# Graph attention layer: edge tiles on another DMA queue, value and weight splits on other engines, a reordered end

## The chip, the cores and the metric

One core of a Trainium2 chip. The metric is the device time of one execution in microseconds, lower is better; the median of several runs counts.

## The reference

1354 nodes with 256 features, 8 heads, one matrix `adj` that serves as both encodings. What is computed:

```python
q = (x @ Wq).reshape(h, n, d); k = (x @ Wk).reshape(h, n, d); v = (x @ Wv).reshape(h, n, d)
a = jnp.einsum('hnd,hmd->hnm', q, k) * d ** -0.5 + adj + adj
a = jnp.where(adj == 0.0, -1000000.0, a)
a = jnp.where(adj == 0.0, 0.0, jax.nn.softmax(a, axis=-1))
out = jnp.einsum('hnm,hmd->hnd', a, v).transpose(1, 0, 2).reshape(n, h * d)
x = layernorm(x + out @ Wout)
```

All of it is fp32. The plain reshape cuts heads out of rows, not out of columns, so each projection goes through DRAM in another layout.

## The kernel before, in words

**Three products for one.** Every fp32 operand is split in two: a high part, rounded to the matmul's fp32r type, and a low part, the difference. A product is three matmuls (`TERMS`): high by high, high by low, low by high. Each split costs one instruction for the high part and one subtraction for the low one, and the engines share these.

**The first stage** transposes x, projects queries and keys (L956 to L973), and spills them to DRAM. `adj` is loaded in 11 row tiles, masked on VectorE and stored as "edge" tiles in DRAM (`escr`). Values are projected in 44 pieces (`values`, L975), evacuated by ScalarE (`evacuate`, L599), stored by SyncE; 8 ahead, the rest in the first five steps of the second stage (`V_BEHIND`).

**The second stage** has 88 steps i, one for head h = i // 11 and row tile t = i % 11. In step i:

- TensorE: `scores(i)` (L993, 18 matmuls into three PSUM banks), at some steps `project` (L1032, 12 matmuls) of an older group, then part of `attend` (L1008). Attention lags: row tiles are gathered in five groups per head (2, 2, 2, 2 and 3 tiles; g = 5h + j), and `attended(i)` says which group and which of the 11 key tiles step i attends to. The wide fifth group of head h - 1 is attended in steps 3 and 4 of head h, group 5h in steps 5 and 6.
- VectorE: `bias` (L760: scores, edge tile and floor to `prob`), `turn_blocks` of the step before (L782: 32x32 block transpose), `denominator` (L773), `low` (L794: low part of the turned probabilities), `product_low` (L809), `add` (L815).
- ScalarE: `exp` (L618), `normalise` (L626), `high` (L632), `product_high` (L641), `values_high` (L649), key splits in step 10.
- GpSimd: `split_q(i + 2)` (L482, two instructions), in steps 4 and 5 `split_v` (L500), in step 5 `split_wo` (L506, three instructions), at even steps `shuffle_last` (L524): eight DMAs, half of the shuffle that turns a group's transposed blocks into the layout of `attend`.
- SyncE: it issues the rest in order (L406 to L443): the edge tile of step i + 3 once `bias(i)` is done, the other half of each shuffle (`shuffle`, L386) once the group is turned and its buffer free, and the loads of the next head's keys, values, queries and output weights.

Waits are semaphore counts written by hand, and each engine runs its instructions in the order of its block. In step 2 `low(5h - 1, 0)` needs the wide group's shuffle, in step 5 `low(5h, 1)` follows `denominator(5)`. The first head differs: in step 4 (`V_SOON`) the value splits of head 0 and the first `high` and `low` come together.

**The end** (L693 to L714, L865 to L938, L1070 to L1108): the last groups are attended, the sums of all heads turned back to rows by `rows_back` in six lots (`LOTS`), x is added (`residual`), and each row tile is normalised (`statistics`, `deviation`, `finish`). For row tiles 8 to 10, which need the last group, `last_low` makes the low part of the attended product in three column parts and `project_rows` multiplies rows by weights directly:

```python
            finish(0, 0, LAST_TILES[0])
            for b in range(3):
                last_low(b)
            for b in range(3):
                last_residual(b)
                statistics(LAST_TILES[b:b + 1], len(LOTS) + b + 1)
            for b in range(3):
                finish(b + 1, LAST_TILES[b], LAST_TILES[b] + 1)
```

Of the kernel before, what the change touches and what calls it, by code (L numbers as in the profile page):

```python
# [78 lines left out]
def program(nc, x, adj, wq, wk, wv, wout, y):  # L79
# [108 lines left out]
    with ExitStack() as ctx:  # L188
# [10 lines left out]
        LOTS = ((0, 1), (8, 9), (10,), (2, 3), (4, 5), (6, 7))  # L199
# [22 lines left out]
        e_loaded = [sem(f"e_loaded{b}") for b in range(EDGES)]  # L222
        e_stored = [sem(f"e_stored{b}") for b in range(EDGES)]
# [13 lines left out]
        pt_hi, pt_lo, av_done = sem("pt_hi"), sem("pt_lo"), sem("av_done")  # L237
# [3 lines left out]
        z_normed, stored = sem("z_normed"), sem("stored")  # L241
# [43 lines left out]
        def edge_buf(i):  # L285

            b = (i + EDGES - 1) % EDGES
            return b, E_IN[b] + 16 * (i // EDGES)
# [24 lines left out]
        def _(sp):  # L313
# [131 lines left out]
            for t in range(TILES):  # L445
                rows = min(P, N - t * P)
                sp.wait_ge(z_normed, t + 1)
                sp.dma_start(y[t * P:t * P + rows, :], z[0:rows, t, :]).then_inc(stored, 16)
# [3 lines left out]
        def _(pool):  # L452
# [47 lines left out]
            def split_v(h, half):  # L500
                k0, k1 = HALVES[half]
                pool.wait_ge(v_hi, 2 * h + half + 1)
                nc.gpsimd.tensor_tensor(v2[1][:, k0:k1, :], vraw[:, k0:k1, :], v2[0][:, k0:k1, :].bitcast(FP32),
                                        ALU.subtract).then_inc(v_lo, 1)

            def split_wo(h):  # L506
                pool.wait_ge(wo_loaded, 16 * (h + 1))
                if h > 0:
                    pool.wait_ge(y_done, GROUPS * h)
                for c in range(DC):  # L510
                    nc.gpsimd.tensor_tensor(wo2[0][:, c, :], wo_raw[:, c, :],
                                            zeros[:, :, :].rearrange("p c n -> p (c n)"), ALU.add).then_inc(wo_hi, 1)
                pool.wait_ge(wo_hi, DC * (h + 1))
                nc.gpsimd.tensor_tensor(wo2[1][:, :, :], wo_raw[:, :, :], wo2[0][:, :, :].bitcast(FP32),
                                        ALU.subtract).then_inc(wo_ready, 1)

# [25 lines left out]

            for i in range(H * TILES):
# [18 lines left out]
            shuffle_last(GROUPS * H - 1)  # L562

        @block.scalar
        def _(act):
# [91 lines left out]

            for i in range(H * TILES):
# [28 lines left out]
                normalise(i)  # L687
                if t in (4, 6, 8) and begun(i) >= 0:
# [16 lines left out]
            high(g, 0)  # L705
            end_high(0)
# [4 lines left out]
            deviation(0, LAST_TILES[0])  # L711
            product_high(g)
# [4 lines left out]
        def _(dve):  # L717
# [42 lines left out]
            def bias(i):  # L760
                t, b = i % TILES, i % 2
                e, landed = edge_buf(i)
                dve.wait_ge(e_loaded[e], landed)
# [38 lines left out]
            def values_low(half):  # L802

                k0, k1 = HALVES[half]
                dve.wait_ge(v_hi, half + 1)
                nc.vector.tensor_tensor(v2[1][:, k0:k1, :], vraw[:, k0:k1, :], v2[0][:, k0:k1, :].bitcast(FP32),
                                        ALU.subtract).then_inc(v_lo, 1)

# [21 lines left out]
            for i in range(H * TILES):  # L830
# [5 lines left out]
                if V_SOON <= i < END:  # L836
                    turn_blocks(i - 1)
                if i == V_SOON:
                    values_low(0)
                    low(0, 0)  # L840
                if i == V_SOON + 1:
                    values_low(1)
# [7 lines left out]
                if i < V_SOON - 1:  # L850
                    turn_blocks(i)
                if (t == 0 or t % 2 == 1 and t >= 3) and begun(i) >= 0:
                    low(begun(i), 1)
# [17 lines left out]
            def last_low(b):  # L871
                n0 = b * P
                n1 = min(n0 + P, COLS[-1])
                dve.wait_ge(o_hi, GROUPS * H)
                nc.vector.tensor_tensor(o2[1][:, :, n0:n1], o_ps[:, :, n0:n1], o2[0][:, :, n0:n1].bitcast(FP32),
# [29 lines left out]
            def finish(n, t0, t1):  # L905
                dve.wait_ge(std_done, n + 1)
                nc.vector.reciprocal(rstd[:, t0:t1], std[:, t0:t1]).then_inc(rstd_done, 1)
                dve.wait_ge(rstd_done, n + 1)
                for t in range(t0, t1):
                    rows = min(P, N - t * P)  # L910
                    nc.vector.tensor_scalar(z[0:rows, t, :], z[0:rows, t, :], mv[0:rows, t, 0:1],  # L911
# [213 lines left out]
```

## Time and profile before

| what | value |
|---|---|
| median of 3 runs (lowest, highest) | 947.01 us (946.74, 947.1) |
| the profiled execution's own time | 946.91 us |
| its span, first to last instruction | 945.1 us |
| mean granted TensorE clock | 0.995 of 2.4 GHz |
| busy: TensorE, VectorE, ScalarE, GpSimd | 97%, 67%, 55%, 44% |

A matmul row's time is that of one pipelined instruction, so matmuls overlap and the distance between starts tells the rate. "[x <-E name Lnnn]" behind a row is the idle time before it and what ended it. DMA-issuing instructions on SyncE and GpSimd show the issue; the landing is told apart. "Share" of DMA is the mean busy share of 16 engines.

### The profile page before, as it was taken

What the parts mean: (1) busy time and instruction counts of PE and PEld (TensorE: products, weight loads), DVE (VectorE), ACT (ScalarE), POOL (GpSimd) and SP (SyncE); (2) the same over time, 40 slices, a digit from 0 to 9 for tenths busy, and PEclk for the clock granted to TensorE, in tenths of its full rate; (3) what the DMA queues carried; (4) which work ended last, traced back from release to release, by engine and by line L of the source; (5) the groups of instructions that cost most, each with busy time, mean ns of one, the idle gap of its engine ahead of it and who ended that gap; (6) DMA issues with size and microseconds to landing.
All of it is one profiled execution on the core that took longest, in us unless ns stands there. A gap on an engine that the chain in (4) does not pass through costs nothing.

```text
span 945.1 us, 14703 instructions
## 1 busy us (share of the span) xinstructions
PE 918.7 (97%) x5605; PEld 842.0 (89%) x5605; DVE 629.7 (67%) x832; ACT 518.3 (55%) x595; POOL 417.8 (44%) x553
## 2 busy tenths in 40 slices
PE   6999999998999999999999999999999999999996
PEld 6999988877989999999999999999999999999986
DVE  5634241128677877786778677777778776868767
ACT  4333354447556656655675566466556646656551
POOL 0001011036444844594467356636654675448520
PEclk9999999999999999999999999999999999999998
DMA  8699997775989697979777978798878978895951
GB/s 299 240 376 364 352 363 255 255 211 143 285 209 254 149 264 186 250 158 261 201 229 166 273 201 219 192 274 175 229 208 220 200 232 233 187 228 123 224 92 59
DMA packets 176701, 213.59 MB, mean 226 GB/s; under 512 B 124248, under 2 KB 145286, under 8 KB 174584
## 3 DMA queue, kind: packets, MB, share of 16 engines
q1 hardware_dynamic: 161784, 184.02, 66.4%
q0 software_dynamic: 14848, 28.64, 16.2%
q8 instruction: 44, 0.72, 0.3%
q14 instruction: 25, 0.20, 0.1%
HBM read 110.70 MB, written 42.29 MB: 162 GB/s over the span
## 4 chain that ended last, share of the span: by engine, by line
PE 81%; DVE 8%; ACT 4%; issue 3%; DMA 3%; POOL 0%; SPq 0%; DVEq 0%; ACTq 0%
PE ps L1027 30%; PE ps L1004 28%; PE ps L970 13%; PE ps L984 6%; PE ps L1040 4%; DVE pt_lo L799 4%; DVE den L777 2%; DMA qraw<-q_spill 2%; ACT pt_hi L639 1%; ACT prob L621 1%; DMA land<-in_wk 1%; ACT o_hi L647 0%; PE ps L1089 0%; DVE z L911 0%; ACT eabs L623 0%
## 5 line engine op out<-in xcount | busy, mean ns | idle before, releaser
L1027 PE MATMUL ps<-pt_hi,v_hi 128*128 128x256 f32 (+3 forms) x880 | 255.4, 290 | 6.6 <-DVE pt_lo L799 6.6
L1027 PE MATMUL ps<-pt_hi,v_lo 128*128 128x256 f32 (+3 forms) x880 | 254.0, 289 | 0.0
L1027 PE MATMUL ps<-pt_lo,v_hi 128*128 128x256 f32 (+3 forms) x880 | 253.8, 288 | 0.0
L540 POOL DMA_DIRECT2D pt_lo<-turned x320 | 197.8, 626 | 85.5 <-PE ps L1027 54.8
L621 ACT ACTIVATE prob<-prob,nmin 128x1354 f32<-128x1354 f32 x88 | 125.8, 1429 | 189.2 <-DVE nmin L769 188.4
L1004 PE MATMUL ps<-k_hi,q_hi 128*128 128x512 f32 x528 | 195.0, 369 | 2.0 <-POOL q_lo L498 2.0
L1004 PE MATMUL ps<-k_lo,q_hi 128*128 128x512 f32 x528 | 195.0, 369 | 0.0
L1004 PE MATMUL ps<-k_hi,q_lo 128*128 128x512 f32 x528 | 193.9, 367 | 0.0
L495 POOL TENSOR_TENSOR q_hi<-qraw,zeros 128x256 fp32r<-128x256 f32 x88 | 71.2, 809 | 251.4 <-PE ps L1004 212.5
L1027 PEld LDWEIGHTS ps<-pt_hi,v_hi 128*128 128x128 f32 (+1 forms) x880 | 166.8, 190 | 10.0 <-issue 10.0
L1027 PEld LDWEIGHTS ps<-pt_lo,v_hi 128*128 128x128 f32 (+1 forms) x880 | 166.8, 190 | 0.0
L1027 PEld LDWEIGHTS ps<-pt_hi,v_lo 128*128 128x128 f32 (+1 forms) x880 | 166.6, 189 | 0.0
L629 ACT ACTIVATE prob<-prob,rden 128x1354 f32<-128x1354 f32 x88 | 125.5, 1426 | 55.3 <-DVE rden L780 54.5
L799 DVE TENSOR_TENSOR pt_lo<-pt_lo,pt_hi 128x1280 fp32r<-128x1280 f32 (+1 forms) x80 | 140.2, 1752 | 21.7 <-ACT pt_hi L639 21.7
L791 DVE STREAM_TRANSPOSE turned<-prob 128x1376 f32<-128x1376 f32 x87 | 139.7, 1606 | 6.5 <-ACT prob L629 6.5
L769 DVE CUSTOM_DVE_ANT_0 prob<-ps,edge,floor 128x1354 f32<-128x1354 f32 x88 | 143.2, 1627 | 0.1
L639 ACT ACTIVATE pt_hi<-pt_lo 128x1280 fp32r<-128x1280 f32 (+1 forms) x80 | 115.1, 1438 | 8.9 <-DMA pt_lo<-turned 8.9
L1004 PEld LDWEIGHTS ps<-k_hi,q_hi 128*128 128x128 f32 x528 | 99.5, 189 | 18.8 <-POOL q_lo L498 2.2
L1004 PEld LDWEIGHTS ps<-k_lo,q_hi 128*128 128x128 f32 x528 | 99.4, 188 | 15.9
L1004 PEld LDWEIGHTS ps<-k_hi,q_lo 128*128 128x128 f32 x528 | 99.3, 188 | 15.7
L765 DVE MEMSET gate<- 128x1 f32 x88 | 5.2, 59 | 154.7 <-PE ps L1004 154.7
L587 ACT ACTIVATE out_buf<-ps 128x1808 f32<-128x1808 f32 x24 | 40.4, 1685 | 79.6 <-PE ps L970 79.6
(96 smaller groups left out, 1259.0 us busy)
## 6 DMA issues: line engine op xcount, KB each, us to landing
edge<-e_spill SPq DMA_DIRECT2D x85, 677.0 KB, 6.2
pt_lo<-turned SPq DMA_DIRECT2D x192, 88.0 KB, 4.9
pt_lo<-turned POOLq DMA_DIRECT2D x192, 88.0 KB, 4.4
kraw<-k_spill SPq DMA_DIRECT2D x8, 1354.0 KB, 8.2
qraw<-q_spill SPq DMA_DIRECT2D x8, 1354.0 KB, 12.1
v_spill<-v_out SPq DMA_DIRECT2D x40, 256.0 KB, 3.6
vraw<-v_spill SPq DMA_DIRECT2D x8, 1280.0 KB
e_spill<-edge SPq DMA_DIRECT2D x11, 677.0 KB, 9.3
```

What stands on the lines that cost most here:

```text
L495: nc.gpsimd.tensor_tensor(hi, src, zeros[:, :, :].rearrange("p c (a w) -> p c a w", a=4), ALU.add).then_inc(q_hi, 1)
L540: pool.dma_start(dst[SQ * q:SQ * q + SQ, 0:nb, a * WIDE[j]:a * WIDE[j] + w], src[SQ * a:SQ * a + SQ, q:BLOCKS:4, 0:w]).then_inc(moved_last ...
L621: nc.scalar.activation(prob[b][:, 0:N], prob[b][:, 0:N], ACT.Exp, bias=nmin[:, b:b + 1], scale=-1.0, accum_out=dsum[:, b:b + 1]).then_inc( ...
L629: nc.scalar.activation(prob[b][:, 0:N], prob[b][:, 0:N], ACT.Copy, scale=rden[:, b:b + 1]).then_inc(normed, 1)
L639: nc.scalar.activation(pt_hi_t[:, k0:k1, 0:c], pt_lo_of(g)[:, k0:k1, 0:c].bitcast(FP32), ACT.Copy).then_inc(pt_hi, 1)
L769: nc.vector.tensor_tensor_reduce(out=prob[b][:, 0:N], in0=score, in1=edge[e][:, :], scale=2.0, scalar=floor[:, t:t + 1], op0=ALU.add, op1= ...
L791: nc.vector.transpose(dst[:, :, SQ * s:SQ * s + SQ], prob[i % 2][:, :].rearrange("p (b w) -> p b w", w=SQ)).then_inc(blocked, 1)
L799: nc.vector.tensor_tensor(p, p.bitcast(FP32), pt_hi_t[:, k0:k1, 0:c].bitcast(FP32), ALU.subtract).then_inc(pt_lo, 1)
L970: last = nc.tensor.matmul(sets[s][:, c, 0:WIN], w2[m][a][:, k, col:col + P], xt2[b][:, k, part * STEP:part * STEP + WIN], start=k == 0 and ...
L984: last = nc.tensor.matmul(ps[0:rows, bank * BANK:(bank + 1) * BANK], xt2[a][:, k, t * P:t * P + rows], wv2[b][:, k, c * BANK:(c + 1) * BAN ...
L1004: last = nc.tensor.matmul(score[:, n0:n1], q2[i % 2][a][:, dc, :], k2[b][:, dc, n0:n1], start=n == 0, stop=n == 5)
L1027: last = nc.tensor.matmul(o_ps[:, d, 0:c], v2[a][0:rows, k, d * P:(d + 1) * P], p, start=k == 0 and n == 0, stop=k == TILES - 1 and n == 2)
```

## The change

Edge loads of the second stage go from SyncE to GpSimd, with semaphores of their own. The low parts of values and weights go from GpSimd to VectorE, the high part of the weights to ScalarE. Key loads of head 1 start at step 2. In the first head the order of a few instructions changes. At the end, the lots of rows change their order, the last attended product is finished in two halves (d = 0, 1), and GpSimd scales row tiles 0 to 7. The core of the diff:

```diff
-        LOTS = ((0, 1), (8, 9), (10,), (2, 3), (4, 5), (6, 7))
+        LOTS = ((0, 1), (2, 3), (8, 9), (10,), (4, 5), (6, 7))
...
         @block.sync
-            for b in range(EDGES):
-                sp.wait_ge(e_stored[b], 16 * len(range(b, TILES, EDGES)))
             for i in range(H * TILES):
-                if i + EDGES < H * TILES:
-                    b, _ = edge_buf(i + EDGES)
-                    sp.wait_ge(biased, i + 1)
-                    sp.dma_start(edge[b][:, :], escr[(i + EDGES) % TILES, :, :]).then_inc(e_loaded[b], 16)
...
-                    if t == (5 if h == 0 else 1):
+                    if t == (2 if h == 0 else 1):
                         sp.wait_ge(k_lo, 3 * (h + 1))
                         sp.dma_start(kraw[:, :, :], kscr[:, :, (h + 1) * N:(h + 2) * N]).then_inc(k_loaded, 16)
...
         @block.gpsimd
                 if i + 2 < H * TILES:
                     split_q(i + 2)
-                if t in (4, 5) and h > 0:
-                    split_v(h, t - 4)
-                if t == 5:
-                    split_wo(h)
+                if i + EDGES < H * TILES:
+                    b, _ = edge_buf(i + EDGES)
+                    pool.wait_ge(biased, i + 1)
+                    pool.dma_start(edge[b][:, :], escr[(i + EDGES) % TILES, :, :]).then_inc(e_again[b], 16)
                 if t % 2 == 0 and t < TILES - 1 and GROUPS * h + t // 2 > 0:
                     shuffle_last(GROUPS * h + t // 2 - 1)
...
             shuffle_last(GROUPS * H - 1)
+            for n, tiles in enumerate((range(4), range(4, LAST_TILES[0]))):
+                pool.wait_ge(rstd_done, n + 1)
+                for t in tiles:
+                    nc.gpsimd.tensor_scalar(z[:, t, :], z[:, t, :], mv[:, t, 0:1], rstd[:, t:t + 1],
+                                            ALU.subtract, ALU.mult).then_inc(z_normed, 1)
...
         @block.scalar
+            def wout_high(h):
+                act.wait_ge(wo_loaded, 16 * (h + 1))
+                if h == 0:
+                    spilled_all(act)
+                else:
+                    act.wait_ge(y_done, GROUPS * h)
+                nc.scalar.activation(wo2[0][:, :, :], wo_raw[:, :, :], ACT.Copy).then_inc(wo_hi, 1)
...
                 if i == V_SOON:
+                    values_high(0, 0)
                     for n in behind[1:]:
                         evacuate(n)
                     behind = ()
-                    values_high(0, 0)
                     high(0, 0)
...
                 normalise(i)
+                if t == (2 if h == 0 else 5):
+                    wout_high(h)
...
+            deviation(0, 4)
             end_high(0)
...
-            deviation(0, LAST_TILES[0])
-            product_high(g)
+            last_high(0)
+            deviation(4, LAST_TILES[0])
+            last_high(1)
...
         @block.vector
-                if V_SOON <= i < END:
+                if V_SOON <= i < END and i != V_SOON + 1:
                     turn_blocks(i - 1)
...
                 if i == V_SOON + 1:
-                    values_low(1)
+                    values_low(0, 1)
+                    low(0, 1)
+                    turn_blocks(i - 1)
...
+                if i == 2:
+                    wout_low(0)
...
+                if t in (3, 4) and h > 0:
+                    values_low(h, t - 3)
+                if t == 6 and h > 0:
+                    wout_low(h)
...
             statistics(LOTS[0], 1)
+            residual(1)
+            statistics(LOTS[1], 2)
             low(g, 0)
             end_low(0)
-            residual(1)
+            inverse(0, 0, 4)
             product_low(g - 1)
...
-            finish(0, 0, LAST_TILES[0])
-            for b in range(3):
-                last_low(b)
+            last_low(0, 0, COLS[-1])
+            inverse(1, 4, LAST_TILES[0])
+            last_low(1, 0, P)
+            last_low(1, P, COLS[-1])
...
         @block.tensor
-                        pe.wait_ge(v_free, V_PIECES)
+                        pe.wait_ge(v_free, V_PIECES - 2)
...
-            attend(g, HALVES[1][0], TILES)
-            for b in range(3):
-                project_rows(b)
+            attend_last(g)
+            for d in range(DC):
+                for b in range(3):
+                    project_rows(b, d)
```

`attend_last` is the second half of `attend` with the halves d outside and a semaphore behind each; `last_high(d)`, `last_low(d, n0, n1)` and `project_rows(b, d)` do one half of what `product_high`, `last_low(b)` and `project_rows(b)` did. `inverse` is the reciprocal out of `finish`. `project(0)` now waits for the two value pieces that `attend` no longer waits for.

## Rows read from the trace of the kernel before

**Rows 1.** Engines of the page: busy us (share of the span) xinstructions

```profile
PE 918.7 (97%) x5605; PEld 842.0 (89%) x5605; DVE 629.7 (67%) x832; ACT 518.3 (55%) x595; POOL 417.8 (44%) x553
```

**Rows 2.** Waits of TensorE, whole run: engine, line, waited for: us, times, longest us

```profile
PE ps L1027 <- DVE pt_lo L799: 6.6, 16, 2.1
...
PE ps L1004 <- POOL q_lo L498: 2.0, 1, 2.0
PE ps L1089 <- DVE o_lo L875: 1.8, 1, 1.8
```

**Rows 3.** Waits of TensorE from 290 to 895 us

```profile
PE ps L1027 <- DVE pt_lo L799: 3.2, 14, 0.3
```

**Rows 4.** Timeline of VectorE, step 5 of a head: start us, us, instruction

```profile
499.25 3.27 DVE L777 SCALAR_TENSOR_TENSOR den<-eabs,nabs,dsum 128x1 f32<-128x1 f32 x1 [0.32 <-ACT eabs L623]
...
502.64 2.18 DVE L799 TENSOR_TENSOR pt_lo<-pt_lo,pt_hi 128x1536 fp32r<-128x1536 f32 x1
```

**Rows 5.** Timeline of GpSimd, the same step

```profile
499.01 3.50 POOL L503 TENSOR_TENSOR v_lo<-vraw,v_hi 128x1536 fp32r<-128x1536 f32 x1
```

**Rows 6.** One line each, L777 and L799: duration ns min/median/max, first and last start

```profile
L777 DVE SCALAR_TENSOR_TENSOR den<-eabs,nabs,dsum x88: 197/220/3271, 152.8 to 905.9; 128x1 f32<-128x1 f32 x88
...
L799 DVE TENSOR_TENSOR pt_lo<-pt_lo,pt_hi x80: 1471/1739/2849, 217.3 to 921.2; 128x1280 fp32r<-128x1280 f32 x32, 128x1536 fp32r<-128x1536 f32 x32, 128x1650 fp32r<-128x1650 f32 x8, 128x1980 fp32r<-128x1980 f32 x8
```

**Rows 7.** Costliest groups of the page: busy us, mean ns, idle before and releaser

```profile
L765 DVE MEMSET gate<- 128x1 f32 x88 | 5.2, 59 | 154.7 <-PE ps L1004 154.7
```

**Rows 8.** Timeline of VectorE, first head, step 5

```profile
219.14 1.63 DVE L769 CUSTOM_DVE_ANT_0 prob<-ps,edge,floor 128x1354 f32<-128x1354 f32 x1
...
225.60 2.85 DVE L799 TENSOR_TENSOR pt_lo<-pt_lo,pt_hi 128x1536 fp32r<-128x1536 f32 x1
```

**Rows 9.** Timeline of ScalarE, first head, step 5

```profile
221.15 1.47 ACT L639 ACTIVATE pt_hi<-pt_lo 128x1536 fp32r<-128x1536 f32 x1
```

**Rows 10.** Windows: us, engines' busy us (xinstructions), granted clock, DMA share, GB/s

```profile
230.00:232.00 2.00, 2.00 (x12) 2.00 (x11) 1.68 (x3) 1.96 (x4) 0.00 (x0) 0.53 0.13 51
...
456.00:460.00 4.00, 4.00 (x36) 4.00 (x35) 3.68 (x6) 3.63 (x5) 1.97 (x3) 1.00 0.01 4
...
484.00:488.00 4.00, 4.00 (x25) 3.74 (x24) 1.77 (x3) 0.25 (x1) 1.41 (x2) 1.00 0.96 389
```

**Rows 11.** The chain that ended last, in order of time: start us, us, what

```profile
228.59 5.97 PE ps L1027 x36
...
249.43 18.43 DMA qraw<-q_spill
...
340.12 4.27 PE ps L1027 x36
...
934.94 3.93 PE ps L1089 x18
```

**Rows 12.** One line, L540, GpSimd's shuffle issues: duration ns min/median/max

```profile
L540 POOL DMA_DIRECT2D pt_lo<-turned x320: 608/627/772, 197.1 to 907.2; - x160
```

**Rows 13.** Timeline of GpSimd, change of heads, steps 0 and 1

```profile
459.85 4.94 POOL L540 DMA_DIRECT2D pt_lo<-turned  x8 [1.96 <-DVE turned L791]
464.80 0.74 POOL L495 TENSOR_TENSOR q_hi<-qraw,zeros 128x256 fp32r<-128x256 f32 x1
```

**Rows 14.** One line, L401: SyncE's last shuffle issue of a wide group

```profile
L401 SPq DMA_DIRECT2D pt_lo<-turned x1: 1449/1449/1449, 466.7 to 466.7; - x1
...
DMA to landing us min/median/max: 5.7/5.7/5.7
```

**Rows 15.** Timeline of ScalarE, step 2 of a head

```profile
474.32 1.57 ACT L639 ACTIVATE pt_hi<-pt_lo 128x1650 fp32r<-128x1650 f32 x1
```

**Rows 16.** Timeline of VectorE, the end

```profile
931.88 2.67 DVE L911 TENSOR_SCALAR z<-z,mv,rstd 128x256 f32<-128x256 f32 x8
...
936.57 0.43 DVE L894 TENSOR_TENSOR z<-ps,z 128x256 f32<-128x256 f32 x1 [1.13 <-PE ps L1089]
...
941.11 0.41 DVE L911 TENSOR_SCALAR z<-z,mv,rstd 74x256 f32<-74x256 f32 x1
```

More of the change, by code:

```diff
@@ L222, in program @@
         e_loaded = [sem(f"e_loaded{b}") for b in range(EDGES)]
+        e_again = [sem(f"e_again{b}") for b in range(EDGES)]
         e_stored = [sem(f"e_stored{b}") for b in range(EDGES)]
@@ L541, in shuffle_last @@
                                        src[SQ * a:SQ * a + SQ, q:BLOCKS:4, 0:w]).then_inc(moved_last[g % 2], 16)
+            for b in range(EDGES):
+                pool.wait_ge(e_stored[b], 16 * len(range(b, TILES, EDGES)))
             for i in range(H * TILES):
@@ L762, in bias @@
                 e, landed = edge_buf(i)
-                dve.wait_ge(e_loaded[e], landed)
+                if i >= EDGES:
+                    dve.wait_ge(e_again[e], landed)
                 dve.wait_ge(scored, i + 1)
@@ L800, in low, with values_low, wout_low @@
                                         ).then_inc(pt_lo, 1)
-            def values_low(half):
+            def values_low(h, half):
                 k0, k1 = HALVES[half]
-                dve.wait_ge(v_hi, half + 1)
+                dve.wait_ge(v_hi, 2 * h + half + 1)
                 nc.vector.tensor_tensor(v2[1][:, k0:k1, :], vraw[:, k0:k1, :], v2[0][:, k0:k1, :].bitcast(FP32),
                                         ALU.subtract).then_inc(v_lo, 1)
+            def wout_low(h):
+                dve.wait_ge(wo_hi, h + 1)
+                nc.vector.tensor_tensor(wo2[1][:, :, :], wo_raw[:, :, :], wo2[0][:, :, :].bitcast(FP32), ALU.subtract
+                                        ).then_inc(wo_ready, 1)
             def product_low(g):
@@ L851, in _ @@
                     turn_blocks(i)
+                if i == 2:
+                    wout_low(0)
                 if (t == 0 or t % 2 == 1 and t >= 3) and begun(i) >= 0:
-                    low(begun(i), 1)
+                    if i != V_SOON + 1:
+                        low(begun(i), 1)
                     if begun(i) > 0:
@@ L903, in statistics, with inverse, finish @@
                     nc.vector.bn_aggr(mv[0:rows, t, :], stats[0:rows, t, :]).then_inc(mean_done, 1)
-            def finish(n, t0, t1):
+            def inverse(n, t0, t1):
                 dve.wait_ge(std_done, n + 1)
                 nc.vector.reciprocal(rstd[:, t0:t1], std[:, t0:t1]).then_inc(rstd_done, 1)
+            def finish(n, t):
+                inverse(n, t, t + 1)
                 dve.wait_ge(rstd_done, n + 1)
-                for t in range(t0, t1):
-                    rows = min(P, N - t * P)
-                    nc.vector.tensor_scalar(z[0:rows, t, :], z[0:rows, t, :], mv[0:rows, t, 0:1],
-                                            rstd[0:rows, t:t + 1], ALU.subtract, ALU.mult).then_inc(z_normed, 1)
+                rows = min(P, N - t * P)
+                nc.vector.tensor_scalar(z[0:rows, t, :], z[0:rows, t, :], mv[0:rows, t, 0:1],
+                                        rstd[0:rows, t:t + 1], ALU.subtract, ALU.mult).then_inc(z_last, 1)
             g = GROUPS * H - 1
@@ L1030, in attend, with attend_last @@
                         last.then_inc(av_done, 1)
+            def attend_last(g):
+                c, (k0, k1) = COLS[-1], HALVES[1]
+                pe.wait_ge(pt_lo, 2 * g + 2)
+                pe.wait_ge(end_lo, 3)
+                for d in range(DC):
+                    for k in range(k0, k1):
+                        rows = min(P, N - k * P)
+                        high, low = (p[0:rows, k, 0:c] for p in (pt_hi_t, pt_lo_of(g)))
+                        for n, (a, p) in enumerate(((0, high), (0, low), (1, high))):
+                            last = nc.tensor.matmul(o_ps[:, d, 0:c], v2[a][0:rows, k, d * P:(d + 1) * P], p,
+                                                    start=False, stop=k == k1 - 1 and n == 2)
+                    last.then_inc(half_done, 1)
             def project(g):
@@ L1085, in project_rows @@
                 bank = LAST_BANK[b] * BANK
-                pe.wait_ge(o_lo, GROUPS * H + b)
+                pe.wait_ge(o_lo, GROUPS * H + (d if b == 0 else 2 * d))
                 pe.wait_ge(y_added, GROUPS * H - 1)
-                for n, (d, (a, p)) in enumerate((d, ab) for d in range(DC) for ab in TERMS):
+                for n, (a, p) in enumerate(TERMS):
                     last = nc.tensor.matmul(ps[0:n1 - n0, bank:bank + D], o2[a][:, d, n0:n1], wo2[p][:, d, :],
-                                            start=n == 0, stop=n == 5)
-                last.then_inc(y_done, 1)
+                                            start=d == 0 and n == 0, stop=d == 1 and n == 2)
+                if d == 1:
+                    last.then_inc(y_done, 1)
             g = GROUPS * H - 1
@@ L1105, in _ @@
             rows_back(5)
-            attend(g, HALVES[1][0], TILES)
-            for b in range(3):
-                project_rows(b)
+            attend_last(g)
+            for d in range(DC):
+                for b in range(3):
+                    project_rows(b, d)
 def kernel(x, adj, L0_gnn_Wq, L0_gnn_Wk, L0_gnn_Wv, L0_gnn_Wout):
```

54 lines of the change are left out of this document (23 added, 31 removed).

## The prediction

> **What bounds the kernel now.** The first view is the table of engines: TensorE is busy 918.7 of 945.1 us [rows 1], so only what lies outside its matmuls, or makes them slow, can be gained. The second is the list of what TensorE waits for. The reader is to see how short it is after the first loads: for `low` (L799) 6.6 us in 16 waits, one wait of 2.0 us for the query split (L498), one of 1.8 us in the last products (L1089) [rows 2]. The same list from 290 to 895 us, seven whole heads, leaves 3.2 us in 14 waits, two per head, by turns 0.20 and 0.26 us [rows 3]. Of the 6.6 us, 3.4 therefore lie in the first head: 1.3 and 2.1. The kernel is bound by TensorE; seven heads hold little, the first head and the end hold the rest.
>
> The third view, the timeline around each wait, gives its cause. In step 5 of a head the one-column `denominator` starts at 499.25 and takes 3.27 us, then `low` ends at 504.82 [rows 4]. GpSimd's value split ran from 499.01 to 502.51 and the `denominator` ends with it [rows 5]; its median is 0.22 us [rows 6]. GpSimd's elementwise work holds VectorE up, and that hold makes the 0.26 us.
>
> **The change part by part.** *Value and weight splits, seven heads.* GpSimd loses two value splits and three weight instructions per head. VectorE gains `values_low` twice and `wout_low`, ScalarE `wout_high`. Nearest price: `low` with the same shapes, 1.47 us for 1280 columns and 1.74 for 1536 [rows 6], so about 0.6 for 512. The first `values_low` stands before the bias of step 4, where VectorE waits for scores (154.7 us over the run [rows 7]): cost 0, up to 1.5 if that wait were gone. For the second I count all 1.74 us in the path: `low` then ends at 504.82 - 3.05 (hold gone) - 0.44 (2.18 back to 1.74) + 1.74 = 503.1. TensorE, which waited 0.26 us for the old one, is free near 504.7, so that wait goes: **-1.8 us** for seven heads. The 0.20 us in step 3 come from a chain that the edit leaves alone. `wout_low` goes behind `product_low`, just ahead of a project; the bias of step 6 starts some 0.7 us earlier with `low` gone from its front, which covers the 0.6. I take 0, bounds 0 and 0.2 per head.
>
> *The first head.* Before, `low(0, 1)` ran from 225.60 to 228.45, behind a block transpose, a value split and a `denominator`. After, it follows `values_low(0, 1)` directly. The bias of step 5 ends at 220.77 [rows 8], `values_low` then at 222.5, the high part is ready at 222.62 [rows 9], so `low` ends near 224.4, or 225.1 with one GpSimd query split in its way. TensorE, which waited 2.1 us for it, needs it near 226.4: the 2.1 us go. The stall costs more than itself. At 230 to 232 us the granted clock is 0.53, the lower level of 1.2 GHz, after 2.1 us without a matmul [rows 10]. The 36 matmuls behind it took 5.97 us, where 36 of the same kind take 4.27 at 2.4 GHz [rows 11]: 1.7 us more. Together **-3.8 us**. The 1.3 us ahead of `low(0, 0)` stay: `values_high` comes earlier, but its `values_low` then meets GpSimd's query split; bounds -0.3 and +0.2. The weight split of this head moves to step 2, where both engines idle for scores.
>
> *The key load of the second head.* It moves from step 5 to step 2 and leaves the stretch in which the query load is on its way. That query load took 18.4 us to land [rows 11], and TensorE's wait of 2.0 us [rows 2] is for the split behind it. 1354 KB at 389 GB/s [rows 10] are 3.6 us, and two edge tiles leave SyncE's queue there. More than the 2.0 us that TensorE waited: **-2.0 us**, bounds 0 and -2.0.
>
> *Edge tiles through GpSimd, 85 loads.* Issue: the nearest row is GpSimd's own shuffle issue, 0.61 to 0.77 us, median 0.63 [rows 12]; eight of them at a time, 5 us, are the upper end. A per-issue price fits one issue: 0.63, less than the elementwise work that left. On SyncE nothing waits for these loads. On GpSimd the load of step i waits for `biased` of step i. Behind that wait stand the next query split, needed two steps later, and at even steps `shuffle_last`, which waits for a transpose that comes after the same bias. Cost 0 on the issuing side.
>
> The data is another matter. At the change of heads GpSimd issues its half of the wide group's shuffle from 459.85 on, after 1.96 us of waiting for the transpose [rows 13]; SyncE issues the other half, and the edge loads of steps 0 and 1 only behind it. The last shuffle, issued at 466.7, lands 5.7 us later, at 472.4 [rows 14]. ScalarE takes it at 474.32 [rows 15]: 1.9 us to spare, on the chain that makes the 0.20 us wait of step 3. After the change the load of step 0 leaves in that wait, near 458, and that of step 1 behind the two query instructions that start at 464.80 [rows 13], near 466.4, both before the shuffle has landed. A tile of 677 KB at 389 GB/s takes 1.8 us of the engines, two 3.6. From 456 to 460 the DMA engines stand idle (share 0.01 [rows 10]), which takes in some 1.5 of it. 3.6 - 1.5 - 1.9 = 0.2 us late per head: **+1.4 us** for seven heads. Bounds: 0, if the packets fit between the others, and 1.7 per head, 12 in all, if none of it does. I take the value near the lower end because the idle stretch is in the row.
>
> A rule of the Trainium skill speaks against this part. "DMA: Bandwidth & Descriptors", section on queues, rings and completion order, says that each DMA engine goes round its queues packet by packet. By it an edge load on a second queue no longer stands behind the shuffle but takes turns with it, and the sum would go from the lower bound to the upper; no row of an edge load on GpSimd's queue exists here to show it.
>
> *The end.* GpSimd scales tiles 0 to 7, which on VectorE took 2.67 us just ahead of the last `o_lo` [rows 16]. The last attended half finishes its two 128-row parts one after the other, so that part 0 is evacuated and projected early. Now TensorE waits 1.8 us [rows 2] and then does 18 matmuls in 3.93 us [rows 11], 0.22 each against 0.12 above: the lower clock again, after that wait. After, nine of the 18 fill that wait. What stays in series is half an evacuation and a part of `o_lo`, some 0.7 us: 1.8 - 0.7 = 1.1, and three matmuls fewer before the first result (0.4 to 0.65). The first `last_residual` at 936.57 moves up by about 1.5 us, and with it the end of the last scaling at 941.52 [rows 16]: **-1.5 us**. GpSimd's scaling has no row. The bounds are VectorE's 0.33 per tile and 1.5; I take 0.75, its own query split on as many columns [rows 13]. Four after 931.9 end by 935, at 1.5 by 938, before the last tiles at 940, behind which the stores queue in any case. The new order of row lots puts two tiles' statistics ahead of a `low`; with the lot no longer awaited I take 0, bounds -0.5 and +0.5.
>
> **Sum:** -1.8 - 3.8 - 2.0 + 1.4 - 1.5 = -7.7 us against the profiled execution's own 946.9 (span 945.1), which stands 0.1 under the median of the runs shown. Forecast 939.3 us.
>
> **The rivals.** *Late shuffles (slower).* Place: the wait for the wide group's shuffle in step 2 of heads 1 to 7. For it: 1.9 us of slack against 3.6 us of edge data that now goes first, with the DMA engines full from 460 on. Against it: the idle stretch before. It decides from 1.3 us per head on (9.1 us of gains without the 1.4): at the upper bound of 1.7 per head the time is 946.9 - 9.1 + 12 = 949.8. Chance 0.09. A lateness of 0.5 to 1.2 per head gives 941 to 946; chance 0.14, mostly still faster. By that rule of the Trainium skill, with its turns, this case would be likelier than I make it.
>
> *The first head stalls again.* GpSimd's query split and VectorE's two subtractions alternate, `low(0, 1)` misses 226.4, and the lower clock follows: +3.8, 943.1 us. For it: the same pair of engines held each other to 2.85 us in this very `low` [rows 8]. Against: 1.3 us to spare even with one split between. Chance 0.10.
>
> *The hold does not go.* Query splits and DMA issues remain on GpSimd, so VectorE could still be held. A query split is 0.75 us long, against 1.6 us of room: the terms stand. Only if a DMA issue held VectorE as a split does would 1.8 be lost, 941.1 us; against it, none of the 320 issues of before took over 0.77 us [rows 12]. Chance 0.05.
>
> *Nothing moves.* Gains and late shuffles cancel, 945 to 949. Chance 0.07.
>
> **How the numbers follow.** The forecast itself, 937 to 941.5, has 0.55. The range runs from 937.0, where nothing is late and the end gives 2 us, to 945.0, which takes in the rival cases of 941 to 945. Left out are slower (0.09), no change (0.07) and a little below, under 0.2 together. Faster by over 0.2% (about what a measurement of this kernel can tell from none: 1.9 us) has 0.84, within it 0.07, slower 0.09.
>
> **What would show it.** Right: the longest `denominator` under 1 us; no TensorE wait of 2 us in the first head and no lower clock there; no TensorE wait for the query split near 268; nine last products ahead of the final `o_lo`. Wrong: ScalarE's high part in step 2 waiting for the shuffle, with TensorE's wait in step 3 above 1 us. The forecast falls if that comes in every head, or if `low(0, 1)` again ends after TensorE is free.

## The result, and the profile after

The changed kernel takes 967.6 us (median of 4 runs, 964.0 to 973.0) against 947.1 for the kernel before in the same runs: ratio 1.022, 95% interval 1.018 to 1.026. It is slower; 939.3 was forecast. The profiled execution took 973.0 us, its span is 971.2; it is the longest of the four, so the differences read from it below add up to 5 us more than the medians differ by.

The starts of each `scores(i)` in both traces tell where the difference of the spans, 26.1 us, came in:

| stretch | measured, us | predicted, us |
|---|---|---|
| first stage | +0.4 | 0 |
| head 0, the wait for `low(0, 1)` and the low clock behind it | -3.8 | -3.8 |
| head 0, `project(0)` in step 7 | +8.4 | 0 |
| start of head 1, the wait for the query split | -2.2 | -2.0 |
| step 3 of heads 1 to 7 | +28.0 | +1.4 |
| the other steps of heads 1 to 7 | -2.4 | -1.8 |
| the end, behind the last scores | -2.4 | -1.5 |

Five stretches went about as forecast. Two did not, and they are 36.4 us. The table of engines answers to [rows 1]: busy us (share of the span) xinstructions.

```profile
PE 926.5 (95%) x5605; PEld 850.3 (88%) x5605; DVE 627.6 (65%) x847; ACT 523.7 (54%) x605; POOL 407.4 (42%) x608
```

TensorE has the same 5605 matmuls and is 8 us longer busy with them. What it waits for answers to [rows 2] (engine, line, waited for: us, times, longest):

```profile
PE ps L1050 <- DVE pt_lo L805: 22.1, 8, 4.7
...
PE ps L1079 <- DVE o_lo L822: 6.7, 3, 5.6
```

The same view from 290 to 925 us, the seven whole heads, answers to [rows 3]:

```profile
PE ps L1050 <- DVE pt_lo L805: 20.8, 7, 4.7
```

Fourteen waits of 0.2 us became seven of 3.0 on average. The seven of 0.26 us are gone as forecast; those of step 3, 1.4 us before, grew to 20.8. The other 8.6 of the 28.0 us are what such a wait does to the clock. The windows around head 2's (us, engines' busy us (xinstructions), granted clock, DMA share, GB/s) show the granted clock at its lower level of 1.2 GHz from 396.5 to 403.4, most of it behind the wait's end at 397.7, with 9 matmuls in 2 us where full speed does 14 or 15:

```profile
397.00:399.00 2.00, 1.30 (x5) 1.33 (x6) 2.00 (x3) 1.59 (x1) 0.00 (x0) 0.50 1.08 180
399.00:401.00 2.00, 2.00 (x9) 2.00 (x8) 1.69 (x4) 1.70 (x3) 0.57 (x1) 0.50 1.17 151
...
403.00:405.00 2.00, 2.00 (x13) 2.00 (x13) 1.08 (x2) 0.00 (x0) 0.00 (x0) 0.91 0.98 328
```

The chain of head 3's step 3 (start us, us, what) names what is late:

```profile
472.43 0.60 SPq L401
...
480.77 8.04 DMA pt_lo<-turned
488.83 1.60 ACT pt_hi L626
490.45 2.33 DVE pt_lo L805
492.92 4.79 PE ps L1050 x30
```

SyncE's last shuffle issue took 8.0 us to land, where the same issue took 5.7 [rows 14], and ScalarE now waits for it. GpSimd's timeline in the same steps answers to [rows 13]:

```profile
471.17 0.56 POOL L537 DMA_DIRECT2D edge<-e_spill  x1 [0.43 <-DVE nmin L775]
472.69 4.99 POOL L520 DMA_DIRECT2D pt_lo<-turned  x8 [0.96 <-DVE turned L797]
...
479.20 0.58 POOL L537 DMA_DIRECT2D edge<-e_spill  x1
```

The edge load of step 0 leaves 1.5 us ahead of GpSimd's half of the shuffle, that of step 1 ahead of SyncE's last issue (480.77). Both moments are those that the prediction named; in heads 2 and 6 the load of step 0 left 1.0 and 1.7 us later, at about the shuffle's own first issue. Counting the packets that start in each microsecond of the trace shows the second tile in the tail of the shuffle:

```
from us   384 B, shuffle, SyncE's queue   5416 B, edge tile, GpSimd's queue
482       432                             0
483       241                             24
484       6                               42
485       121                             60
486       483                             5
```

In head 0 the same thing happens to group 1: ScalarE's `high` waits 6.1 us for its shuffle, then TensorE 5.6 us for `o_lo`, and the granted clock goes to half:

```profile
236.60 1.27 ACT L626 ACTIVATE pt_hi<-pt_lo 128x1280 fp32r<-128x1280 f32 x1 [6.15 <-DMA pt_lo<-turned]
```

### The profile page after: what moved, and what is told of

It is laid out like the page before. It is cut to its first block, busy times and chain, and to the rows that moved or that the text cites. A ratio compares the mean times of both kernels' runs of the same rounds, so it can differ in the third digit from the quotient of the medians.

```text
span 971.2 us, 14700 instructions
## 1 busy us (share of the span) xinstructions
PE 926.5 (95%) x5605; PEld 850.3 (88%) x5605; DVE 627.6 (65%) x847; ACT 523.7 (54%) x605; POOL 407.4 (42%) x608
## 4 chain that ended last, share of the span: by engine, by line
PE 70%; DVE 9%; DMA 8%; SPq 7%; issue 3%; ACT 2%; DVEq 0%; ACTq 0%
PE ps L1050 25%; PE ps L1027 22%; PE ps L993 13%; DMA pt_lo<-turned 8%; SPq L401 7%; PE ps L1007 6%; PE ps L1079 4%; DVE pt_lo L805 2%; DVE k_lo L762 2%; DVE turned L797 2%; DVE prob L775 1%; ACT pt_hi L626 1%; DMA land<-in_wk 1%; DVE o_lo L822 1%; PE ps L1065 1%
## 5 line engine op out<-in xcount | busy, mean ns | idle before, releaser
L492 POOL TENSOR_TENSOR q_hi<-qraw,zeros 128x256 fp32r<-128x256 f32 x88 | 76.7, 871 | 274.4 <-PE ps L1027 252.6
L1050 PEld LDWEIGHTS ps<-pt_hi,v_hi 128*128 128x128 f32 (+1 forms) x868 | 167.8, 193 | 23.6 <-issue 23.5
```

What stands on the lines that cost most here:

```text
L492: nc.gpsimd.tensor_tensor(hi, src, zeros[:, :, :].rearrange("p c (a w) -> p c a w", a=4), ALU.add).then_inc(q_hi, 1)
L1050: last = nc.tensor.matmul(o_ps[:, d, 0:c], v2[a][0:rows, k, d * P:(d + 1) * P], p, start=k == 0 and n == 0, stop=k == TILES - 1 and n == 2)
```

## The experiments

**First: which part?** Three kernels are the changed one with parts undone; a fourth is the kernel before with the edge loads alone.

*Edge loads back on SyncE's queue.*

```diff
 @block.sync
+                if i + EDGES < H * TILES:
+                    b, _ = edge_buf(i + EDGES)
+                    sp.wait_ge(biased, i + 1)
+                    sp.dma_start(edge[b][:, :], escr[...]).then_inc(e_again[b], 16)
 @block.gpsimd
-                if i + EDGES < H * TILES: (the same load)
```

> The changed kernel with its edge loads back on SyncE's queue, all else as changed (key load of head 1 still at step 2). Theory A, edge loads on GpSimd's queue make the wide group's shuffle land late: the waits of step 3 in heads 1 to 7 fall from 1.1 to 4.7 us back to 0.3 us or less, the half-clock stretches behind them go, and about 28 us come back: 938 to 942 us. The stall of the first head (5.6 us at project(0)) stays or shrinks a little. Theory B, VectorE's and ScalarE's added splits or their new order make the waits of step 3: the time stays within 3 us of 967.6.

Measured 938.1 us (937.7 to 940.0), ratio to before 0.991 [0.988, 0.993]. From 290 to 890 us TensorE waits:

```profile
PE ps L1050 <- DVE pt_lo L805: 1.5, 7, 0.2
```

The 20.8 are back to the 1.5 of before, and the stall of the first head, which was expected to stay, is gone too. Theory B falls.

*Key load of head 1 back at step 5, edge loads on GpSimd.*

```diff
-                    if t == (2 if h == 0 else 1):
+                    if t == (5 if h == 0 else 1):
```

> The changed kernel with the key load of head 1 back at step 5 (edge loads stay on GpSimd). Theory A, the key load issued at step 2 stands ahead of group 1's shuffle and makes it late: the 5.6 us wait at project(0) in head 0 and the half clock behind it go (8.4 us), the 2.0 us wait for the query split comes back: 961 to 963 us. Rival, the edge loads on GpSimd's queue make group 1's shuffle late as they do the wide ones: the wait at project(0) stays above 3 us and the time is 967 to 970 us.

Measured 973.6 us (968.5 to 974.7): no faster than the changed kernel (964.0 to 973.0), where 6 us were expected. The wait at `project(0)` did go, with 0.9 us now at `project(1)`, but the query split's came back as 5.4 us and not 2.0:

```profile
PE ps L1027 <- POOL q_lo L495: 5.4, 1, 5.4
```

So neither part makes the first head's stall at `project(0)` alone: the early key load and the early edge tiles together do.

*Both undone.*

> The changed kernel with both undone: edge loads on SyncE's queue and key load at step 5; what stays is the splits off GpSimd, the reordered first head and the end. If the prediction's other terms are right (splits 1.8, more by the step-6 reading of 3.4; first head 3.8; end 1.5 to 2.4), with the 2.0 us query wait back: 937 to 940 us, no TensorE wait above 0.5 us in heads 1 to 7. If the splits' new places do cost something that the edge loads hid: 943 us or more.

Measured 945.4 us (941.7 to 946.8), in the range of the second case but not for its reason. Heads 1 to 7 hold no wait above 0.21 us, but:

```profile
PE ps L1027 <- POOL q_lo L501: 7.0, 1, 7.0
```

The wait is 5.0 us longer than before. The 3.8 us that the first head gains all turn up in it, as the wait ends when the query load has landed and been split, however early TensorE is; the rest is that it ends 1.2 us later. The low clock behind it costs another 2.5 us.

*Edge loads on GpSimd as the only change to the kernel before.*

> The kernel before with one edit alone: edge loads through GpSimd's queue. Theory A: waits of 1 to 5 us in step 3 of heads 1 to 7 with half-clock stretches, 965 to 978 us (28 us more than before; some more if GpSimd's value and weight splits, which stay here, also delay the loads, which wait behind them on GpSimd). Theory B, the splits are needed for it: 947 to 950 us.

Measured 997.6 us (989.3 to 1000.2), ratio 1.052 [1.046, 1.057]. More than expected. With the value and weight splits still on GpSimd its edge loads leave later (32 of 85 more than 2 us behind the end of the bias that they wait for, 12 in the changed kernel), and TensorE waits in many places, which were not traced one by one:

```profile
PE ps L1029 <- DVE pt_lo L801: 27.3, 19, 4.7
PE ps L1006 <- POOL q_lo L493: 9.1, 3, 5.3
PE ps L1042 <- DVE o_lo L814: 8.9, 8, 2.1
```

**Second: which tile, and its moment or its queue?** In the first four the edge loads stay on GpSimd; in heads 1 to 7 one or two are issued in step 2, behind a wait for the landed shuffle.

```diff
+                if h > 0 and t == 2:
+                    g = GROUPS * h - 1
+                    pool.wait_ge(moved[g % 2], SHUFFLE * (g // 2 + 1))
+                    pool.wait_ge(moved_last[g % 2], SHUFFLE_LAST * (g // 2 + 1))
+                    for n in (0, 1):
+                        (the edge load of step n)
-                if i + EDGES < H * TILES:
+                if i + EDGES < H * TILES and (h == 0 or t not in (0, 1)):
```

> The changed kernel (edge loads stay on GpSimd's queue), but in heads 1 to 7 the loads of steps 0 and 1 are issued in step 2, after GpSimd has waited for the whole wide shuffle to land. Theory A, it is the moment: those two tiles of 677 KB travel while the shuffle does and delay it. Then the waits of step 3 fall to 0.3 us and with them their half clock: about 28 us of the 967.6, 939 to 943 us, with the 5.6 us stall of the first head left; unless the edge of step 3 now comes late itself (it has from about 17 to 23 us after the head's start). Rival, the queue: GpSimd's shuffle issues or its splits are slower with edge loads on the same queue wherever they stand: waits of 1 us or more remain in step 3, 955 us or more.

Measured 948.2 us (946.7 to 952.1). Step 3 waits 0.2 us in each head, so the moment it is. The time is 5 to 9 us above the expectation, which took the 28 us of the profiled execution (973.0) off the median of 967.6, 5.4 us too much; new are three `o_lo` waits of 0.9 to 1.5 us in step 5 of heads 1, 4 and 5. The first head's wait at `project(0)` stayed, as expected, at 3.1 us.

*Only the load of step 1 held* (`for n in (1,)`).

> The same with only the load of step 1 held; that of step 0 is issued in GpSimd's wait for the transpose, as changed. By the prediction's own figure the idle stretch of the DMA engines covers 1.5 us of that tile's 1.8 and ScalarE has 1.9 us to spare, so this tile alone costs nothing: 939 to 943 us. If the tile of step 0 is not covered (its packets flow with the shuffle's first ones), waits of 0.2 to 1.5 us remain in step 3: 943 to 955 us.

Measured 948.9 us (945.6 to 951.7). Step 3 waits 0.2 us in five heads, 1.3 and 0.8 in two.

*Only step 1, issued behind the load of step 2, which so leaves at its changed time.*

> The changed kernel with the load of step 1 alone held until the wide shuffle has landed, and issued behind the load of step 2, which so leaves at its changed time (in the earlier run that held step 1, the load of step 2 stood behind it and came late too). If the tile of step 1 makes the lateness: step 3 waits as in that run, 947 to 950 us. If the tile of step 2, issued 20.6 us after the head's start while the shuffle's last packets travel, has its share: waits of 0.5 to 2 us remain in most heads, 952 to 962 us.

Measured 953.5 us, with a wide spread (944.5 to 962.0). Step 3 waits 3.3 us, the sum over seven heads (3.2 in the run before); what else was lost lies in `o_lo` waits of 1.4 to 2.4 us in three heads. The time alone would have spoken for the tile of step 2; the waits do not.

*Only the load of step 2 held.*

> The opposite: steps 0 and 1 as changed, the load of step 2 held until the wide shuffle has landed. If the tile of step 1 makes the lateness: 963 to 968 us, waits in step 3 as in the changed kernel. If the tile of step 2 has its share: 952 to 960 us.

Measured 962.3 us (960.7 to 966.5). Step 3 waits stay, up to 4.6 us.

*Step 1's tile at the same moment, on SyncE's own queue* (on the best version, below).

```diff
                 for a in range(2):
                     for q in range(4):
+                        if a == 1 and q == 2 and j == GROUPS - 1 and g < GROUPS * H - 1:
+                            load_edge((g + 1) // GROUPS * TILES + 1)
                         sp.dma_start(dst[...], src[...]).then_inc(moved[g % 2], 16)
...
-                if i + EDGES < H * TILES:
+                if i + EDGES < H * TILES and (h == 0 or t != 1):
                     load_edge(i)
```

> The best version (934.9 us, all edge loads on SyncE) with the load of step 1 of heads 1 to 7 issued on SyncE's own queue between the sixth and the seventh of its eight issues of the wide shuffle, about 14.5 us after the head's start, the moment at which the changed kernel issues it on GpSimd. If the moment makes the lateness: the shuffle lands 2 to 4 us later and step 3 waits 0.5 to 3 us per head: 942 to 955 us. If a second queue is needed: 935 to 937 us.

Measured 945.2 us (943.3 to 950.6), 10.3 above its base of 934.9; by the starts of `scores` 9.7 us of it come in step 3 of heads 1 to 7. TensorE from 285 to 905 us:

```profile
PE ps L1055 <- DVE pt_lo L810: 9.5, 7, 2.6
```

*Half of step 1's tile on GpSimd's queue.*

```diff
+                    c = N // 2 if h > 0 and t == 1 else N
-                    pool.dma_start(edge[b][:, :], escr[(i + EDGES) % TILES, :, :])
+                    pool.dma_start(edge[b][:, 0:c], escr[(i + EDGES) % TILES, :, 0:c])
```

> The changed kernel with the tile of step 1 of heads 1 to 7 loaded in its first 677 columns alone (half the bytes; the other half of the buffer keeps what an earlier step left). If the lateness goes by the tile's bytes: the shuffle lands about 1.5 us earlier than in the changed kernel and half of the waits of step 3 and most half-clock stretches go: 950 to 960 us. If the issue or the queue as such makes it: 964 to 970 us.

Measured 955.5 us (950.4 to 965.4), 12 below the changed kernel, as the bytes would have it. This kernel leaves out half of a tile, so its time alone counts.

*Steps 0 and 1 on SyncE behind the shuffle, the other tiles on GpSimd.*

> The changed kernel with the loads of steps 0 and 1 of heads 1 to 7 on SyncE's queue, behind the wide shuffle; the other loads stay on GpSimd's queue, none is held. If only the tiles that travel with the wide shuffle cost anything (step 1 most, step 2 some): waits of step 3 up to 1 us in single heads, no late edge tile in later steps, 942 to 948 us with the first head's 5.6 us stall left. If GpSimd's queue as such is slow for edge tiles: 955 us or more.

Measured 942.9 us (941.1 to 946.2). Step 3 waits 1.4 us, the sum over seven heads, as before the change; the first head's wait, 3.9 us, is the main thing left.

One quantity orders the waits of step 3 in these runs, though not all of their times: when the last packet of the wide shuffle landed, counted from the head's first matmul of `scores`.

| kernel | landing, us: mean of heads 1 to 7 (lowest, highest) |
|---|---|
| before | 20.5 (19.6, 21.5) |
| changed | 25.0 (23.3, 26.8) |
| edge loads on SyncE | 20.8 (19.9, 22.4) |
| steps 0 and 1 held | 20.3 (19.5, 21.5) |
| step 1 held, and step 2 behind it | 22.0 (20.8, 23.5) |
| step 1 held alone | 22.3 (21.3, 23.7) |
| step 2 held alone | 25.2 (23.2, 27.9) |
| steps 0 and 1 on SyncE, behind the shuffle | 21.1 (19.8, 23.8) |
| best version | 20.8 (19.7, 21.8) |
| best version, step 1 inside the shuffle on SyncE | 23.5 (22.0, 24.8) |

The tile of step 0 delays the landing by 1.7 us (20.3 to 22.0), that of step 1 by 2.7 (22.3 to 25.0), that of step 2 not at all. On SyncE's own queue, at the same moment, step 1's tile costs 2.7 as well (20.8 to 23.5). In the first run that held step 1, landings at 23.50 and 23.02 gave TensorE waits of 1.31 and 0.83 us: both put the point from which lateness counts at 22.2.

**Third: the other terms.** *The value and weight splits back on GpSimd, on the version with edge loads on SyncE:* `split_v` and `split_wo` as before, without `wout_high`, `wout_low` and the `values_low` of heads 1 to 7.

> The version with edge loads on SyncE and the key load at step 2 (938.1 us), with one part more undone: the value splits of heads 1 to 7 and all weight splits back on GpSimd (high part of the weights too). If those moves give what the profiles show from step 4 of head 1 to the end of the scores (2.4 us; the prediction said 1.8): 940 to 941 us, with a denominator of 3 us in step 5 and a TensorE wait of 0.26 us behind it. If the gain is not theirs: 938 us. If GpSimd's weight split delays the first head's projection: above 942 us.

Measured 941.7 us (940.1 to 943.6). The two small waits per head are back, 3.0 us in 14 (290 to 900 us), and the long `denominator` with them (start us, us):

```profile
315.38 3.25 DVE L802 SCALAR_TENSOR_TENSOR den<-eabs,nabs,dsum 128x1 f32<-128x1 f32 x1 [0.32 <-ACT eabs L631]
```

By the starts of `scores`, this kernel gains nothing on the kernel before from step 4 of head 1 to the last scores (0.06 us); with the splits moved it is 2.4.

*Value load of head 1 behind the query load.*

```diff
-                    if t == 6:
+                    if t == (7 if h == 0 else 6):
                         sp.wait_ge(v_lo, 2 * (h + 1))
```

> The version with edge loads on SyncE and the key load at step 2 (938.1 us), with the value load of head 1 issued behind the query load (step 7) and no longer ahead of it (step 6). If the 1.7 us wait for the query split at the start of head 1 is a matter of bytes ahead of the query load (1.39 MB at 389 GB/s are 3.6 us), that wait and the half clock behind it (1.5 us) go: 935 to 936 us, and the query load lands in about 14 us, not 18. If the query load is held by something else: 938 us.

Measured 934.9 us (934.2 to 936.2), ratio 0.987 [0.986, 0.989]: the best version, faster than both kernels. The wait for the query split is gone, and the load lands in 7.9 us, much sooner than the 14 expected; why 3.6 us of bytes make 10 us of landing is open. Line L423 with the value load ahead of it, then behind it:

```profile
DMA to landing us min/median/max: 18.0/18.0/18.0
```

```profile
DMA to landing us min/median/max: 7.9/7.9/7.9
```

*Row tiles 0 to 7 scaled on VectorE again, on the best version.*

```diff
+            inverse(1, 4, LAST_TILES[0])
+            for t in range(LAST_TILES[0]):
+                nc.vector.tensor_scalar(z[:, t, :], z[:, t, :], mv[:, t, 0:1], rstd[:, t:t + 1], ...)
             last_low(0, 0, COLS[-1])
```

> The best version so far (edge loads on SyncE, key load at step 2, value load of head 1 behind the query load, 934.9 us) with row tiles 0 to 7 scaled on VectorE again, 2.67 us just ahead of the last product's low part, as before the change; the two halves of that product stay. If TensorE's end waits for that low part, as the prediction has it, about 2 us are lost: 936.5 to 938 us. If the halves alone make the gain at the end, or the scaling fits into an idle stretch of VectorE: 935 us.

Measured 938.7 us (936.7 to 939.5). The wait ahead of the last products is back:

```profile
PE ps L1127 <- DVE o_lo L887: 1.5, 1, 1.5
```

From the last scores to the end of the last scaling the profiles have 43.2 us before, 42.5 here and 40.7 in the best version: 1.7 us are this edit's and 0.7 the other edits' of the end, the halves and the order of lots, which were not told apart. The edit also puts ScalarE's `deviation` of tiles 4 to 7 ahead of `last_high(0)`, as VectorE needs it earlier. Of the 3.8 us between the medians the profiles put 2.1 into the first stage, where the two programs are the same.

*The order of the first head as before, on the best version:* `values_high(0, 0)` behind the evacuations, `turn_blocks` and `denominator` ahead of `low(0, 1)`.

> The best version so far (934.9 us) with the order of the first head as before: ScalarE's high part of the values behind the evacuations, VectorE's block transpose of step 4 and the denominator ahead of low(0, 1). If that order made the first head's stall of 2.1 us and the half clock behind it (3.8 us in all): 938 to 939 us. If it was GpSimd's weight split of step 5, which is gone here, that held VectorE: 935 us.

Measured 936.7 us (935.0 to 938.3). The wait for `low(0, 1)` is 0.17 us, not 2.1, and the stretch keeps 3.4 of its 3.8 us. `low(0, 1)` itself (start us, us) answers to [rows 8]:

```profile
224.51 1.74 DVE L805 TENSOR_TENSOR pt_lo<-pt_lo,pt_hi 128x1536 fp32r<-128x1536 f32 x1
```

It takes 1.74 us, not 2.85. With the order new and GpSimd's splits back (the first experiment of this group) there was no such wait either: either edit is enough. The other 1.6 us between the profiled spans of this kernel and the best version lie in the first stage, where the two programs are the same.

## Why the prediction was wrong

**Edge tiles: the step that failed.** The prediction had the two tiles arriving "both before the shuffle has landed", 3.6 us of DMA time, minus 1.5 of idle stretch, minus 1.9 of slack: 0.2 us late per head. Right were the place, both moments of issue in five heads of seven, and the slack (1.7: 20.5 to 22.2). Wrong were the other two terms.

- *The idle stretch as cover.* The load of step 0 is issued 1.5 us ahead of GpSimd's half of the shuffle, but 1.3 ahead of SyncE's, and its tile delays the landing by 1.7 us, where 1.8 - 1.5 = 0.3 was counted. In head 3, issued at 471.2, its packets start from 472.4 on. By 473.7, where the shuffle's first packet would start if it came 8.9 us after the head's first matmul as before the change, 50 of the 128 have started; when it does start, at 474.6, 116 have. So the tile took 2.2 us to get out of the way, not 1.8, against 1.3 us of idle time. In heads 2 and 6, where the load left later, the shuffle's first packet is 2.1 and 3.0 us later than before; over the seven heads it is 1.5 later on average (10.3 against 8.9), most of the 1.7.
- *The price of a tile.* "677 KB at 389 GB/s" is the rate of a stretch in which edge tiles travel alone [rows 10]. Step 1's tile delays the shuffle by 2.7 us, not 1.8. In the packet counts above, 482 and 486 have 432 and 483 shuffle packets; 483 to 486, with the tile, has 368 in three microseconds, some 1000 fewer. By that rate the tile took about 2.2 us from the shuffle, an estimate from one head.

1.7 + 2.7 = 4.4 us, less 1.7 of slack, is 2.7 late; TensorE's waits are 3.0 on average. The bound named for this, 1.7 per head, was below that as well, as it took the same 3.6 us for the whole cost.

**The clock behind a wait.** In the first head the prediction counted the 36 slow matmuls behind a 2.1 us wait. In the rival "late shuffles" it did not: 1.7 us per head stood as 12 us. In the changed kernel the five waits of 2.6 to 4.7 us brought the lower clock, those of 2.3 and 1.1 did not: 8.6 us in all. The length of the wait alone does not decide, as 2.1 us [rows 2] brought it in the first head before the change [rows 10]. Together, 28.0 us where 1.4 was taken; that rival had the right mechanism, the wrong price, and a chance of 0.09.

**The second queue.** The Trainium skill ("DMA: Bandwidth & Descriptors", section on queues, rings and completion order) has each DMA engine go round its queues packet by packet, and the prediction noted that by it the sum would go to the upper bound. Packets of both queues do start in the same microsecond (24 beside 241, 60 beside 121), which agrees with that rule but does not show the turns, as the counts take all 16 engines together. And the run with the tile on SyncE's own queue shows the same 2.7 us, with two of the shuffle's eight issues behind the tile in one queue, so the turns are not needed: the tile's moment is enough. On SyncE, before the change, the load stood behind the last shuffle issue in program order, and that order was the protection.

**The first head, +8.4 us.** No step of the prediction looked at what the key load meets in step 2; it counted only what it leaves in step 5. Undoing either the key load or the edge loads takes the whole 5.6 us wait at `project(0)` away, so it needs both; that it is the sum of their bytes ahead of group 1's shuffle is likely and not shown. The size is not steady: in the kernels above that hold a tile, whose first head is the changed one's, the wait is 3.1 to 4.7 us.

**The query wait.** It went as forecast by luck, because `project(0)` had made TensorE 8.4 us late. With edge loads on SyncE 1.7 us of it stay, and 1.5 more by the low clock. The step that failed is the addition: 3.8 us won ahead of a wait set by DMA lengthen that wait by 3.8 us, and the key load's 3.6 us are to be held against 2.0 + 3.8, not against 2.0.

**Splits:** mechanism right (0.06 against 2.4 us with them back), the term 1.8 was 0.6 small, and what the 0.6 are was not traced. **First head's `low(0, 1)`:** size right, 3.8. The old stall needed both the old order and GpSimd's weight split, as undoing either is enough; the prediction gave the gain to the order. **The end:** 2.4 for 1.5. GpSimd's scaling is nearer to the upper bound of 1.5 than to the 0.75 taken:

```profile
948.26 6.13 POOL L548 TENSOR_SCALAR z<-z,mv,rstd 128x256 f32<-128x256 f32 x4 [13.10 <-DVE rstd L924]
...
959.88 4.83 POOL L548 TENSOR_SCALAR z<-z,mv,rstd 128x256 f32<-128x256 f32 x4 [5.48 <-DVE rstd L924]
```

Seven tiles take 1.2 us each and one 2.5; the last is done at 964.7, and VectorE's last scaling ends only at 967.58. The second half of the products runs at full speed now, 0.12 us apart, which the term left out.

What stays open: how the delay goes by a tile's size (the half tile's time fell by 12 us; its profile is of its longest execution, 965.4 us, and settles no landing), and why holding a tile makes `o_lo` late in some heads and not in others.

## What to carry to other kernels

A load that stands behind another transfer in one queue is held back by that order; moved to a queue that is free, it leaves as soon as its own wait allows, so look at what travels at that moment and who waits for its last packet. An idle stretch of the DMA engines covers a load only as far as its packets have left when those of the next transfer come (here 50 of 128), and every wait of TensorE is to be priced with the slow matmuls behind it. Gains ahead of a wait that DMA sets do not add to the cure of that wait: compare the cure with the wait as the gains leave it.

## What the runs showed that was not expected

SyncE's half of the shuffle, in 384-byte packets, keeps the DMA engines full at half the rate of 5416-byte edge packets: 511 packets start from 469.0 to 470.0 in the kernel before, with no edge tile beside them, which is 196 GB/s. The windows around that, and then with step 1's tile in the shuffle in the changed kernel, have (last two columns: DMA share, GB/s):

```profile
468.00:471.00 3.00, 3.00 (x20) 2.74 (x19) 0.47 (x2) 1.37 (x1) 0.53 (x1) 1.00 1.23 194
```

```profile
483.00:486.00 3.00, 3.00 (x24) 2.87 (x23) 2.62 (x4) 0.91 (x1) 2.06 (x3) 1.00 1.08 275
```

So a tile's bytes at 389 GB/s [rows 10] understate what it does to such a neighbour.

Two executions, of the version with edge loads on SyncE and of the best one, began `scores(0)` 1.9 us earlier than the others, all of it between 12 and 18 us, where TensorE's one wait, 0.6 us, is the same in both and the granted clock is 1.00; the cause is open, and the times given by steps above leave this stretch out.
